# SyncE's transfers of a mixer step in another sequence

## The diff under test

The issues of SyncE in a mixer step stand in another sequence, each with the waits that it had. Before: X load, raw weights, ga rows (for attention), scale rows, store, gb rows. After: X load, store, gb rows, ga rows, scale rows, raw weights. Nothing else is edited.

```diff
                                      ).then_inc(x_in.sem, 16)
-                    if has(a):
-
-                        stage_lo.wait(sp, b)
-                        stage_in.wait(sp, b)
-                        sp.dma_start(w_stage, w12[bass.ds(a * P, P), :]).then_inc(stage_in.sem, 16)
-                        attn_ok.wait(sp, b)
-                        ga_in.wait(sp, b)
-                        sp.dma_start(mod_ga, mod_rows[bass.ds(a, 1), 0:C].to_broadcast([P, C])
-                                     ).then_inc(ga_in.sem, 16)
-
-                    def scale_rows():
-
-                        h2_ok.wait(sp, b - 1)
-                        cs_in.wait(sp, b - 1)
-                        sp.dma_start(mod_cs.rearrange("p q c -> p (q c)"),
-                                     mod_rows[bass.ds(b, 1), C:3 * C].to_broadcast([P, 2 * C])
-                                     ).then_inc(cs_in.sem, 16)
-
                     def gain_rows(rows, k, signal):
...
-                    if has(b):
-                        scale_rows()
                     if has(c):
                         x1_ok.wait(sp, c)
...
                         gain_rows(h2_last, b, last_gain)
+                    if has(a):
+                        attn_ok.wait(sp, b)
+                        ga_in.wait(sp, b)
+                        sp.dma_start(mod_ga, mod_rows[bass.ds(a, 1), 0:C].to_broadcast([P, C])
+                                     ).then_inc(ga_in.sem, 16)
+                    if has(b):
+
+                        h2_ok.wait(sp, b - 1)
+                        cs_in.wait(sp, b - 1)
+                        sp.dma_start(mod_cs.rearrange("p q c -> p (q c)"),
+                                     mod_rows[bass.ds(b, 1), C:3 * C].to_broadcast([P, 2 * C])
+                                     ).then_inc(cs_in.sem, 16)
+                    if has(a):
+
+                        stage_lo.wait(sp, b)
+                        stage_in.wait(sp, b)
+                        sp.dma_start(w_stage, w12[bass.ds(a * P, P), :]).then_inc(stage_in.sem, 16)
```

## The computation

```python
mod = (_silu(L0_c) @ L0_wmod).reshape(16, 6, 1, -1)
sa, ca, ga, sb, cb, gb = (mod[:, i] for i in range(6))
ga = (2 * (ga >= 0) - 1) * jnp.maximum(jnp.abs(ga), 0.25)   # gb likewise
h = _layernorm(x) * (1 + ca) + sa
# attention: i, f, g = h @ Wi, h @ Wf, h @ Wg; i and f through a causal depthwise conv of 4 taps
#   forget = sigmoid(f);  i = silu(i) * (1 - forget);  o_t = forget_t * o_(t-1) + i_t
#   o = o * rsqrt(mean(o * o) + eps) * g_norm_weight * silu(g);  return o @ Wo
x = x + ga * attention(h)
h = _layernorm(x) * (1 + cb) + sb
# experts: rn = layernorm(h) * ln_gamma + ln_beta; probs = softmax(rn @ gate_w.T)
#   top 2 of 8, weights rw;  y_e = gelu(rn @ w1_e.T) @ w2_e.T;  sum of rw * y_e
x = x + gb * experts(h)
```

## Baseline

| | |
|---|---|
| median of 3 runs | 1012.14 us (1006.86 to 1016.0) |
| profiled execution, its own time | 1012.4 us |
| its span | 1009.7 us, mean granted TensorE clock 0.917 |
| PE busy | 845.1 us (84%) |
| DVE busy | 727.7 us (72%) |
| ACT busy | 406.1 us (40%) |
| POOL busy | 530.4 us (53%) |
| L638 (once per mixer step), first and last start | 59.9 and 518.8 us |

### Its profile

How to read it: one execution, slowest core, us unless ns; L and a number is a source line. 1 busy time by engine, 2 the same in 40 slices (tenths; PEclk the granted TensorE clock), 3 DMA queues, 4 the chain that set the end, 5 groups by cost and what they waited for, 6 DMA issues and landing times. The chain is left out here.

```text
span 1009.7 us, 24352 instructions
## 1 busy us (share of the span) xinstructions
PE 845.1 (84%) x6272; PEld 631.4 (63%) x6273; DVE 727.7 (72%) x2252; ACT 406.1 (40%) x721; POOL 530.4 (53%) x418
## 2 busy tenths in 40 slices
PE   4699969779797887979754059999999999999995
PEld 3355545445455454535434048998899999999984
DVE  4669968778788787878667436767677777777674
ACT  3266645455555555556332022332233333332321
POOL 1034555765567655666444605655565555555555
PEclk9799989889999899989875579999999999999998
DMA  4511356444544345534455646777777777777675
GB/s 147 155 30 53 119 151 161 141 117 151 161 156 143 119 151 161 148 131 119 120 141 189 251 156 130 141 141 136 140 145 134 150 132 146 136 146 133 133 136 68
DMA packets 108462, 139.22 MB, mean 138 GB/s; under 512 B 10240, under 2 KB 93440, under 8 KB 108432
## 3 DMA queue, kind: packets, MB, share of 16 engines
q1 hardware_dynamic: 57344, 65.41, 25.2%
q0 software_dynamic: 30688, 52.45, 24.5%
q10 hardware_dynamic: 20400, 21.02, 6.9%
HBM read 72.15 MB, written 66.69 MB: 138 GB/s over the span
## 5 line engine op out<-in xcount | busy, mean ns | idle before, releaser
L1349 POOL DMA_INDIRECT out_x<-arena x142 | 227.9, 1605 | 199.9 <-DMA out_x<-arena 82.1
L646 POOL DMA_INDIRECT sorted_x<-arena x128 | 130.1, 1016 | 113.5 <-DMA arena<-mod_rows 65.7
L1491 PE MATMUL bank<-WEH,arena 128*128 x568 | 154.9, 273 | 0.7 <-DVE arena L1433 0.7
L1475 PE MATMUL bank<-arena,WEH 128*128 128x256 f16 x568 | 155.2, 273 | 0.0
L1476 PE MATMUL bank<-arena,WEH 128*128 128x256 f16 x568 | 155.3, 273 | 0.0
L1477 PE MATMUL bank<-arena,WEL 128*128 128x256 f16 x568 | 155.2, 273 | 0.0
L1493 PE MATMUL bank<-WEH,arena 128*128 x568 | 154.8, 273 | 0.0
L1492 PE MATMUL bank<-WEL,arena 128*128 x568 | 154.8, 273 | 0.0
L1389 ACT ACTIVATE arena<-bank 128x512 f32<-128x512 f32 x142 | 82.8, 597 | 116.8 <-PE bank L1477 93.6
L1379 ACT ACTIVATE arena<-bank 128x512 f16<-128x512 f32 x71 | 42.4, 597 | 187.0 <-PE bank L1462 187.0
L1179 PE MATMUL bank<-arena,WFH 128*128 128x512 f16 x256 | 102.6, 401 | 0.0
(11 more groups left out here) (202 smaller groups left out, 1908.6 us busy)
## 6 DMA issues: line engine op xcount, KB each, us to landing
arena<-sorted_x ACTq DMA_DIRECT2D x71, 260.0 KB
arena<-sorted_x SPq DMA_DIRECT2D x71, 256.0 KB
X<-in_x SPq DMA_DIRECT2D x16, 512.0 KB, 11.7
arena<-in_w SPq DMA_DIRECT2D x16, 512.0 KB, 3.9
out_x<-X SPq DMA_DIRECT2D x16, 512.0 KB, 6.9
arena<-mod_rows SPq DMA_DIRECT2D x16, 512.0 KB, 11.9
arena<-mod_rows SPq DMA_DIRECT2D x16, 256.0 KB, 5.2
sorted_x<-arena SPq DMA_DIRECT2D x5, 516.0 KB, 7.1
```

Of the source, the lines that this page charges most:

```text
L646: pool.indirect_dma_start(sorted_x, bass.IndirectOffsetOnAxis(ap=slots_b[s][:, i:i + 1], axis=0), buffer[:, i % J], None).then_inc(scatter ...
L1349: pool.indirect_dma_start(out, bass.IndirectOffsetOnAxis(ap=index[s][:, t:t + 1], axis=0), yo[s][:, t], None, compute_op=ALU.add).then_inc ...
L1475: nc.tensor.matmul(dst, WEH[:, cols], xh[s][:, m], start=m == 0, stop=False)
L1491: nc.tensor.matmul(dst, gh[r][:, f, tok], WEH[:, cols], start=f == 0, stop=False)
```

## Timing with the edit

Change in run time: -4.9%.

| | before | after |
|---|---|---|
| median | 1012.73 us (4 runs, 1006.86 to 1016.0) | 962.45 us (4 runs, 960.71 to 963.76) |
| ratio | 1 | 0.9509, 95% interval 0.9462 to 0.9555 |
| span of the profiled execution | 1009.7 us | 961.3 us |
| mean granted TensorE clock | 0.917 | 0.939 |
| PE / DVE / ACT / POOL busy, us | 845.1 / 727.7 / 406.1 / 530.4 | 832.5 / 723.6 / 403.1 / 535.5 |

The account below looks back on a forecast made before the run. It took GpSimd's loop through the late gb rows to set the 31.27 us mixer step. Nine steps of 3 us plus about 7 us from the rest gave 34 us: 1012.1 - 34 = 978 us, between 962 and 998 us.

Parts of the forecast that it names:

- The cause: Mixer stage: gb rows queued behind GpSimd's weight subtraction land 15.0 us later, delaying its first scatter; the new order cuts this.
- this loop: Mixer step: 15.0 us for transfers after the subtraction plus 16.3 us of GpSimd, setting the old 31.27 us step.
- The gain per step: Steady mixer step: from 31.27 to 28.3 us, 3 us less.
- TensorE's stall before the transposes of h2: Mixer step: TensorE was to get back most of 3.92 us.
- VectorE's 2.72 us: Mixer step: a VectorE wait of 2.72 us, to be got back.
- VectorE's 1.17 us before the scaling: Mixer step: VectorE's wait before its scaling, 1.17 us, perhaps got back as well.
- The next loop: Mixer step: from ACT's normalising by way of h2 back to the landed scatter, about 27 us.
- the sum of 34 us: Whole mixer: nine steps times 3 us plus about 7 us from the rest, taken off 1012.1 us.
- its term for everything but nine steps: Mixer steps other than the nine showing the gb wait outright: about 7 us, some gaining less at lower TensorE clock.
- ACT's wait for the landed scatter: Mixer step: 5.91 us of ACT waiting, placed on the next loop.
- The way to no gain: Mixer: lower-clock TensorE/VectorE loop as long as the old, and bunched transfers delay last scatters; near 1008 us; within 1%: 0.10.

## Afterwards

### Why the prediction was right, and where its sum fell short

**The cause: right.** The prediction held that SyncE's gb rows, queued behind the wait for GpSimd's weight subtraction, landed 15 us after it and held up GpSimd's first scatter and with it the shift of h2, and that the new order cuts this loop. Two runs show it. With the gb rows alone moved ahead of that wait, and all other transfers left behind it, the kernel took 966.32 us, 0.9495 of the kernel before; the whole change has 0.9509. With only the raw weights (whose issue carries the wait) moved to the end it took 955.84 us, ratio 0.9398. GpSimd's wait for the gb rows, 65.7 us in nine steps, is gone after the change. Made late again by another wait, in a sequence otherwise new, they brought the time to 1087.18 us, ratio 1.0729. So the main cause of the 50.3 us is that the gb rows no longer wait for the subtraction.

**The gain per step: right.** Forecast were 3 us a step and a new step of 28.3 us. Eleven steps in the middle of the mixer lost 35.4 us, 3.2 us each, and the new step is 316.9 / 11 = 28.8 us. TensorE's stall before the transposes of h2 fell from 3.92 to 0.58 us and VectorE's 2.72 us vanished, as priced; VectorE's 1.17 us before the scaling, called possible, was not regained (1.55 us after). The next loop, from ACT's normalising of h2 round to the landed scatter, was put at about 27 us. In the new kernel ACT still waits for that scatter, 84.8 us in 13 steps. So this loop most likely sets the new step, and at 28.8 us it is longer than it was put.

**The step that fell short: the sum of 34 us, in its term for everything but nine steps.** It counted nine steps of 3 us and 7 us for the rest, without a working of its own for the last steps. The eleven middle steps alone gave 35.4 us, and the stretch from the last but one full step to the experts' first transposes another 17.0 us (105.7 to 88.7). The prediction took ACT's wait for the landed scatter as unchanged by the new order. In the last two full steps it was not: all five transfers, gb rows included, were issued by the end of the last scatter instruction, and ACT, which needs that scatter landed, started 11.3 and 9.3 us behind it; with the new order it is 4.0 and 4.2 us. With the gb rows alone moved it was 5.4 and 5.7 us, so they are the larger part of that delay.

The quicker landing explains 11.0 of the 17.0 us. The other 6.0 us are a pause of GpSimd among the last scatters, 8.25 us before and 2.25 us after, whose cause stays open. A kernel with the new sequence from mixer step 13 on, and the old one up to there, took 16.0 us less than the kernel before (1002.56 against 1018.59 us), so the end gains by itself. The forecast of 978 us lay 15.6 us above the measured 962.45, at the edge of its range.

**The way to no gain: did not happen, but a part of it is real.** The fear was that X load, store and raw weights together would hold back the last scatters. In nine steps of the loop ACT started 6.4 us behind the last scatter on the mean, where it had been 6.0: a little worse, and far less than the loop gained. That burst costs more than this comparison shows: with the store moved out of it, to behind the scale rows, the mean is 5.0 us and the kernel took 944.79 us, ratio 0.9287. TensorE's clock did not fall either; its mean rose from 0.917 to 0.939.

**What the gb rows cost where they stood is not only their lateness.** With the gb rows issued first behind the subtraction, GpSimd's waits for them fell from 65.7 to 28.8 us, but ACT's waits for the scatter rose from 87.6 to 138.2 us and the kernel took 1024.49 us, ratio 1.0086. There the transfer of the gb rows, 8.9 us from issue to landing, stood in front of the last scatters, and ACT started 10.3 us behind them on the mean, 4.3 us later than before. What GpSimd had won, ACT lost.

### What to carry to other kernels

An engine that issues transfers in program order should issue them in the order in which their waits are met: one wait on a late signal makes all behind it late, although their own waits had long been met. Here, in the step looked at, the gb rows landed 15 us after that signal. Before moving an issue, look at what it will land beside: here a transfer in front of a small one that an engine waits for cost as much as a late one. And when a gain per step is summed, the first and last steps, where issues come in another rhythm, need a look of their own in the trace.

### What the runs showed of the hardware

- 512 KB of gb rows, one row of 1 KB read for all 128 partitions and four times over, take 8.2 us from issue to landing almost alone in the queue, in the kernel that issues them late. In the new kernel the raw weights, 512 KB of distinct data, take 3.7 us. Small pieces alone do not explain it: the X load, 512 KB in pieces of 1 KB as well, but distinct, takes 5.9 us there with raw weights and store beside it. Why the repeated row is slow was not tried.
- GpSimd's scatters and SyncE's transfers are on different queues, yet the landing of a scatter depends on what SyncE issued around it: ACT, released by it, started 4.0 us behind the last scatter when raw weights and store had been issued around it, 10.4 us when gb rows, raw weights and ga rows had, and 11.3 us when five transfers had. By the Trainium skill, "DMA: Bandwidth & Descriptors", section "Issuing engines are not separate DMA queues", transfers begun by different engines run on the same 16 DMA engines and interleave. The traces agree, by these landings.
- A stall of TensorE costs more than its length. In one step of the kernel before, with 3.92 us of stall before the transposes of h2, the next matmuls ran longer than those after the change, where the stall was 0.58 us. Timeline of PE, before:

```profile
310.13 0.63 PE L1179 MATMUL bank<-arena,WFH 128*128 128x512 f16 x1
310.56 0.63 PE L1180 MATMUL bank<-arena,WFH 128*128 128x512 f16 x1
310.99 0.63 PE L1181 MATMUL bank<-arena,WFL 128*128 128x512 f16 x1
```

They start 0.43 us apart and are 0.63 us long; the granted clock from 310.10 to 311.60 was 0.50, the lower of the two levels (1.2 GHz). A few matmuls later, from 313.50 on, it was 1.00 again (2.4 GHz), and the same matmuls are 0.38 us long and 0.22 us apart. In the new kernel it was 1.00 all through the same place, from 288.60 to 296.00. Over the whole kernel the mean granted clock rose from 0.917 to 0.939 with the change, and was 0.893 in the kernel with late gb rows, where TensorE stood idle for 8.76 us at the same place.
